# Patch embedding of a small vision tower: patches taken from image strips on the chip, or pixels laid out by the loads

## The edit

The patches are no longer cut, turned and copied on the chip. Each group is loaded by 24 DMAs (2 shifts x 3 channels x 4 rows of patches) into a tile in which a partition is a row of pixels of one channel, in two copies that are shifted against each other by 8 columns; a run in memory is one image row of 64 pixels, 256 bytes. The embedding uses a strided view of this tile as stationary operand: for each of 8 columns j, 96 partitions (3 channels x 16 rows x 2 shifts) by 119 tokens, 16 elements apart. So it takes 8 matmuls with 96 rows in place of 6 with 128. The weights of the embedding are turned to match, in 16 transposes in place of 12. The pixels are loaded twice, 672 KB a group in place of 336 KB. GpSimd's copy, the 8 transposes and ScalarE's two copies of a group are removed. Four of the early loads (w_qkv, scale, w_in, w_out) are issued from ScalarE's queue.

```diff
-STRIPS = PER * CHANNELS * GRID
-CHUNKS = CHANNELS * PATCH * PATCH // 128
+SHIFTS = 2
+COLUMNS = PATCH // SHIFTS
+PIXEL_ROWS = CHANNELS * PATCH
+SLAB = TOKENS * PATCH
...
-        w_tok_raw = sb("w_tok_raw", [HALF, 2, CHUNKS * 128])
-        w_tok = sb("w_tok", [128, CHUNKS, EMBED])
+        w_tok_raw = sb("w_tok_raw", [HALF, 2, PIXEL_ROWS * PATCH])
+        w_tok = sb("w_tok", [SHIFTS * PIXEL_ROWS, COLUMNS, EMBED])
...
-        strips = sb("strips", [STRIPS, 2, PATCH, SIDE])
-        patches = sb("patches", [STRIPS, GRID, PATCH * PATCH])
-        patchT = sb("patchT", [128, CHUNKS, ROWS])
+        pixels = sb("pixels", [SHIFTS * PIXEL_ROWS, 2, PER, SLAB])
...
+        TURNS = COLUMNS // 2
+        LOADS = 16 * SHIFTS * CHANNELS * GRID
...
-            all_strips = a["x"].rearrange("b c (y r) w -> (b c y) (r w)", r=PATCH)
+            by_row = a["x"].rearrange("b c (y r) w -> c r b y w", r=PATCH)
...
-            def load_strips(g, p):
-
-                after(sp, S["strips_cut"], g - 1)
+            def load_pixels(g, p):
+
+                after(sp, S["embedded"], g - 1)
                 first = g * PER if not isinstance(g, int) else min(g * PER, LAST_IMAGE)
-                sp.dma_start(strips[:, p].rearrange("s r w -> s (r w)"),
-                             all_strips[bass.ds(first * CHANNELS * GRID, STRIPS), :]).then_inc(strips_in[p], 16)
+                for shift in range(SHIFTS):
+                    for c in range(CHANNELS):
+                        for y in range(GRID):
+                            to = SHIFTS * PATCH * c
+                            left = PATCH - COLUMNS * shift + SIDE * y
+                            sp.dma_start(pixels[to + shift:to + SHIFTS * PATCH:SHIFTS, p, :, left:left + SIDE],
+                                         by_row[c, :, bass.ds(first, PER), y]).then_inc(pixels_in[p], 16)
 
             load(ld_const, consts[:, :], table)
             load(ld_tok, w_tok_raw[:, :, :], a["L0_tok_W"].rearrange("(k p) n -> p k n", k=2))
             load(ld_tok, start_rows[0:1, :], row(a["L0_tok_b"]))
             load(ld_tok, start_rows[1:2, :], a["cls_tok"].rearrange("a b n -> (a b) n"))
-            load_strips(0, 0)
+            load_pixels(0, 0)
             load(ld_bias, b_o0[:, :], a["L0_attn_b_out"].partition_broadcast(ROWS))
-            load(ld_qkv, w_qkv0[:, :, :], a["L0_attn_w_qkv"].rearrange("(k p) n -> p k n", k=2))
-            load(ld_qkv, scale_b[:, :], a["L0_attn_scale"].partition_broadcast(HALF))
-            load_strips(1, 1)
-            load(ld_ffn, w_in_raw[:, :, :], a["L0_ffn_w_in"].rearrange("(k p) n -> p k n", p=128))
-            load(ld_ffn, w_out_raw[:, :, :], a["L0_ffn_w_out"].rearrange("(k p) n -> p k n", k=2))
+            load_pixels(1, 1)
             load(ld_lin, w_qkv1_raw[:, :, :], a["L1_attn_Wqkv"].rearrange("(k p) n -> p k n", k=2))
...
-                load_strips(2 * pair, 0)
-                load_strips(2 * pair + 1, 1)
-            load_strips(GROUPS - 1, (GROUPS - 1) % 2)
+                load_pixels(2 * pair, 0)
+                load_pixels(2 * pair + 1, 1)
+            load_pixels(GROUPS - 1, (GROUPS - 1) % 2)
...
-            pool.memset(pad_pool[:, :], 0.0)
-            pool.memset(patchT[:, :, :], 0.0)
+            pool.memset(pixels[:, :, :, 0:COLUMNS], 0.0)
...
-            def p_strips(g, p):
-
-                pool.wait_ge(strips_in[p], 16 * (g // 2 + 1) if isinstance(g, int) else 8 * (g - p) + 16)
-                after(pool, S["patches1"], g)
-                pool.tensor_tensor(pad_pool[:, :], pad_pool[:, :], ones[:, 0:1], ALU.mult)
-                pool.tensor_copy(patches[:, :, :].rearrange("p x (r c) -> p x r c", r=PATCH),
-                                 strips[:, p].rearrange("p r (x c) -> p x r c", x=GRID)).then_inc(S["strips_cut"], 1)
...
+            act.dma_start(w_qkv0[:, :, :], a["L0_attn_w_qkv"].rearrange("(k p) n -> p k n", k=2)).then_inc(ld_qkv, 16)
+            act.dma_start(scale_b[:, :], a["L0_attn_scale"].partition_broadcast(HALF)).then_inc(ld_qkv, 16)
+            act.dma_start(w_in_raw[:, :, :], a["L0_ffn_w_in"].rearrange("(k p) n -> p k n", p=128)).then_inc(ld_ffn, 16)
+            act.dma_start(w_out_raw[:, :, :], a["L0_ffn_w_out"].rearrange("(k p) n -> p k n", k=2)).then_inc(ld_ffn, 16)
...
-            for k in range(0, CHUNKS, 2):
-                evac(w_tok[:, k:k + 2, :], (E0 if k % 4 == 0 else E1)[:, 0:2 * EMBED].rearrange("p (k n) -> p k n", k=2), k // 2 + 1)
+            for k in range(0, COLUMNS, 2):
+                evac(w_tok[:, k:k + 2, :], (E0 if k % 4 == 0 else E1)[0:SHIFTS * PIXEL_ROWS, 0:2 * EMBED].rearrange("p (k n) -> p k n", k=2),
+                     k // 2 + 1)
...
-            def a_patchT(n, bank_tile, turned, done_sem):
-
-                def step(g, p):
-                    act.wait_ge(turned, g + 1)
-                    if n == 0:
-                        after(act, S["embedded"], g)
-                    act.copy(patchT[:, n::2, :].rearrange("p c (b t) -> p c b t", t=TOKENS)[:, :, :, 1:TOKENS],
-                             bank_tile[:, 0:STRIPS * GRID].rearrange("p (b c t) -> p c b t", b=PER, c=CHANNELS)) \
-                        .then_inc(done_sem, 1)
-                return step
...
-                if k == 4:
-                    pe.wait_ge(setup_act, 1)
+            for k in range(0, COLUMNS, 2):
+                if k >= 4:
+                    pe.wait_ge(setup_act, k // 2 - 1)
                 for j in range(2):
                     for e in range(2):
-                        last = turn((E0 if k % 4 == 0 else E1)[:, j * EMBED + e * HALF:j * EMBED + (e + 1) * HALF],
-                                    w_tok_raw[:, e, (k + j) * 128:(k + j + 1) * 128], ident[0:HALF, 0:HALF])
+                        by_column = w_tok_raw[:, e, :].rearrange("p (r j) -> p j r", j=COLUMNS)
+                        last = turn((E0 if k % 4 == 0 else E1)[0:SHIFTS * PIXEL_ROWS, j * EMBED + e * HALF:j * EMBED + (e + 1) * HALF],
+                                    by_column[:, k + j], ident[0:HALF, 0:HALF])
                 last.then_inc(setup_turned, 1)
...
-            pe.wait_ge(setup_act, 3)
+            pe.wait_ge(setup_act, TURNS)
+            pe.wait_ge(setup_pool, 1)
...
-            def t_patches(n, bank_tile, freed, done_sem):
-
-                def step(g, p):
-                    pe.wait_ge(S["strips_cut"], g + 1)
-                    after(pe, freed, g)
-                    dst = bank_tile[:, 0:STRIPS * GRID].rearrange("p (s x) -> p s x", x=GRID)
-                    for x in range(GRID):
-                        last = turn(dst[:, :, x], patches[:, x, 128 * n:128 * (n + 1)], ident[0:STRIPS, 0:STRIPS])
-                    last.then_inc(done_sem, 1)
-                return step
-
             def t_embed(g, p):
-                pe.wait_ge(S["patchT0"], g + 1)
-                pe.wait_ge(S["patchT1"], g + 1)
-                for k in range(CHUNKS):
-                    last = pe.matmul(E0[0:ROWS, 0:EMBED], patchT[:, k, :], w_tok[:, k, :], start=k == 0, stop=k == CHUNKS - 1)
+                pe.wait_ge(pixels_in[p], LOADS * (g // 2 + 1) if isinstance(g, int) else LOADS // 2 * (g - p) + LOADS)
+                after(pe, S["qk_copied2"], g)
+                by_column = pixels[:, p].rearrange("r b (t w) -> r w (b t)", w=PATCH)
+                for j in range(COLUMNS):
+                    last = pe.matmul(E0[0:ROWS, 0:EMBED], by_column[:, j], w_tok[:, j, :], start=j == 0, stop=j == COLUMNS - 1)
                 last.then_inc(S["embedded"], 1)
 
             def t_norm0(g, p):
                 pe.wait_ge(S["norm0"], g + 1)
+                after(pe, S["qk_copied1"], g)
                 for k in range(2):
                     last = turn(parts(E1, 2)[0:HALF, k], norm0[:, k * HALF:(k + 1) * HALF], ident[0:ROWS, 0:ROWS])
...
-                (0, t_patches(1, E1, S["qk_copied1"], S["patches1"])), (4, t_num_turn), (2, t_proj0),
-                (0, t_patches(0, E0, S["qk_copied2"], S["patches0"])), (3, t_int_out), (1, t_dots(0)), (0, t_embed),
+                (4, t_num_turn), (2, t_proj0), (3, t_int_out), (1, t_dots(0)), (0, t_embed),
```

More of the change, by code:

```diff
@@ L285, in build @@
         result = sb("result", [ROWS, 2, EMBED])
-        pad_pool = sb("pad_pool", [128, 1])
         pad_act = sb("pad_act", [128, 1])
@@ L301, in build @@
         step_names = """
-            strips_cut patches0 patches1 patchT0 patchT1 embedded h0_copied h0_biased stats0 moments0 spread0 rstd0
+            embedded h0_copied h0_biased stats0 moments0 spread0 rstd0
             norm0 norm0_turned norm0T v_half0 v_half1 v_copied0 v_copied1
@@ L319, in build @@
         RUN = {n: sem("run_" + n) for n in "v_att v_in v_out v_lin v_last p_ffn p_lin p_gate p_head p_last".split()}
-        strips_in = [sem("strips_in0"), sem("strips_in1")]
+        pixels_in = [sem("pixels_in0"), sem("pixels_in1")]
         stored = [sem("stored0"), sem("stored1")]
@@ L432, in _ @@
             for g in range(2, 4):
-                load_strips(g, g % 2)
```

(25 more changed lines are left out.)

## The computation

```python
def _L0_tok_ref(x, W, b):
    ...
    x = x.reshape(B, Cc, gh, p, gw, p)
    x = x.transpose(0, 2, 4, 1, 3, 5)
    patches = x.reshape(B, gh * gw, Cc * p * p)
    return jnp.einsum('blf,ef->ble', patches, W) + b
...
h = _L0_tok_ref(x, L0_tok_W, L0_tok_b)
h = jnp.concatenate([jnp.broadcast_to(cls_tok, (h.shape[0], 1, h.shape[2])), h], axis=1)
h = h + _L0_attn_ref(_layernorm(h, axis=-1), ...)     # 12 heads of 64, top 12 of 17 scores kept
h = h + _L0_ffn_ref(_layernorm(h, axis=-1), ...)      # ternary weights
h = h + _L1_attn_ref(_layernorm(h, axis=-1), ...)     # linear attention, causal, gated
h = h + _L1_ffn_ref(_layernorm(h, axis=-1), ...)
return h
```

## The kernel as it stood

| | before |
|---|---|
| time, median of 3 runs | 706.76 us (705.49 to 708.31) |
| time of the profiled execution | 714.39 us |
| span in the profile | 712.6 us |
| TensorE (PE) busy | 626.2 us, 88% |
| VectorE (DVE) busy | 533.0 us, 75% |
| GpSimd (POOL) busy | 349.8 us, 49% |
| ScalarE (ACT) busy | 252.5 us, 35% |
| DMA | 10082 packets, 14.92 MB |

### Its profile

The page is one execution under the profiler, slowest core; times in us unless marked ns, Lnnn a source line. Parts: engine busy times, 40 slices in busy tenths (PEclk is TensorE's granted clock), DMA queues, the critical chain, the costliest instruction groups (busy, mean ns, idle before and its releaser), DMA issues.

```text
span 712.6 us, 15246 instructions
## 1 busy us (share of the span) xinstructions
PE 626.2 (88%) x5065; PEld 525.9 (74%) x5065; DVE 533.0 (75%) x2148; ACT 252.5 (35%) x640; POOL 349.8 (49%) x884
## 2 busy tenths in 40 slices
PE   4397889999999999999999999999999999878562
PEld 3186767978788788887878778887887887766451
DVE  0607356898988989898898988989898898754432
ACT  2013214534335353443534435353443533232110
POOL 2001003456566465665556656465665556444432
PEclk9958869999999999999999999999999999565555
DMA  8710010000000000000000000000000000000000
GB/s 213 172 39 1 1 40 1 20 21 7 20 7 22 10 21 22 7 19 5 19 24 5 19 5 19 20 10 19 5 0 5 2 7 7 1 7 0 7 1 7
DMA packets 10082, 14.92 MB, mean 21 GB/s; under 512 B 2081, under 2 KB 7426, under 8 KB 9846
## 3 DMA queue, kind: packets, MB, share of 16 engines
q1 hardware_dynamic: 7734, 12.69, 7.0%
q10 hardware_dynamic: 2304, 1.67, 0.8%
HBM read 12.68 MB, written 1.67 MB: 20 GB/s over the span
## 4 chain that ended last, share of the span: by engine, by line
PE 55%; DVE 24%; POOL 8%; issue 7%; ACT 3%; DMA 2%; DVEq 0%; SPq 0%; POOLq 0%; ACTq 0%
PE bank_embed L1196 11%; PE bank_lin L1345 6%; PE bank_embed L1169 5%; DVE kept L708 4%; PE bank_att L1262 4%; PE bank_att L1252 4%; PE bank_att L1075 4%; POOL rstd L476 2%; POOL rstd_h L476 2%; PE bank_lin L1361 2%; PE bank_embed L1184 2%; DMA scale_b<-L_attn_scale 2%; DVE stats L661 2%; DVE top L700 2%; PE bank_embed L1075 2%
## 5 line engine op out<-in xcount | busy, mean ns | idle before, releaser
L1196 PE MATMUL bank_embed<-norm0T,w_qkv 96*128 96x119 f32 x912 | 122.7, 293 | 8.9 <-issue 6.7
L1196 PEld LDWEIGHTS bank_embed<-norm0T,w_qkv 96*128 96x128 f32 x912 | 116.1, 207 | 11.2 <-issue 6.7
L475 POOL TENSOR_TENSOR spread<-moments,gain_eps 119x1 f32<-119x1 f32 x57 | 10.9, 191 | 125.5 <-DVE moments L663 125.5
L1184 PE MATMUL bank_embed<-w_qkv,norm0T 96*119 96x384 f32 x152 | 60.0, 523 | 1.8 <-ACT norm0T L956 1.8
L476 POOL TENSOR_TENSOR rstd<-spread,minus_half 119x1 f32<-119x1 f32 (+1 forms) x95 | 55.4, 583 | 7.4
L523 POOL TENSOR_TENSOR feat_k<-feat_qk,consts 96x238 f32<-96x238 f32 x38 | 23.1, 626 | 73.0 <-DVE feat_qk L823 73.0
L688 DVE TENSOR_REDUCE scores<-bank_att 119x51 f32<-119x357 f32 x76 | 36.5, 521 | 16.2 <-PE bank_att L1222 15.0
L1345 PE MATMUL bank_lin<-feat_qk,feat_k 32*119 32x119 f32 x456 | 46.6, 297 | 1.3 <-DVE weightsT L732 1.3
L1345 PEld LDWEIGHTS bank_lin<-feat_qk,feat_k 32*119 32x119 f32 x456 | 39.0, 199 | 9.3 <-issue 5.0
L1169 PE MATMUL bank_embed<-w_tok,patchT 128*119 128x192 f32 x228 | 45.2, 352 | 0.7 <-ACT patchT L949 0.5
L476 POOL TENSOR_TENSOR rstd_h<-spread_h,minus_half 119x12 f32<-119x12 f32 x19 | 43.3, 2277 | 1.5
(11 more groups left out here) (227 smaller groups left out, 1512.2 us busy)
## 6 DMA issues: line engine op xcount, KB each, us to landing
strips<-x SPq DMA_DIRECT2D x19, 336.0 KB
w_qkv<-L_attn_w_qkv SPq DMA_DIRECT2D x1, 1728.0 KB, 12.1
out<-result ACTq DMA_DIRECT2D x18, 89.2 KB
w_in_raw<-L_ffn_w_in SPq DMA_DIRECT2D x1, 768.0 KB, 17.3
w_tok_raw<-L_tok_W SPq DMA_DIRECT2D x1, 576.0 KB
w_o<-L_attn_w_out SPq DMA_DIRECT2D x1, 576.0 KB
w_qkv_raw<-L_attn_Wqkv SPq DMA_DIRECT2D x1, 432.0 KB
w_out_raw<-L_ffn_w_out SPq DMA_DIRECT2D x1, 384.0 KB, 18.0
```

The costliest lines, as they stand in the source:

```text
L1184: last = pe.matmul((E0, E1)[n][0:ROWS, 0:384], norm0T[:, k, :], w_qkv0[:, k, 2 * INNER + n * 384:2 * INNER + (n + 1) * 384], start=k == 0, ...
L1196: last = pe.matmul(parts((E0, E1, E0)[n], 4)[:, j], w_qkv0[:, k, tile * 128:(tile + 1) * 128], norm0T[:, k, :], start=k == 0, stop=k == 1)
```

## A guess before measuring

The prediction took a load-bound start-up, then a steady chain of waits between a nearly always busy TensorE and VectorE. Its sum was 707 + 8 for the start + about 1 for weight-load risk, likeliest 716 us, range 700 to 738.

## Measured

The edit cost 4.1% of the run time.

| | before | changed |
|---|---|---|
| time, median of 10 runs | 708.42 us | 738.40 us |
| ratio | | 1.0413 (1.0364 to 1.0462) |
| span of the profiled execution | 712.6 us | 745.7 us |
| PE busy | 626.2 us | 642.8 us |
| DVE busy | 533.0 us | 525.7 us |

The changed kernel is 4.1% slower, by 30 us. The profiled execution of it took 747.49 us, 9 us above its median; its rows are used for where the time lies, and the ratio for how much it is.

A forecast was written before the change was run, and what follows sets the result against it.

The forecast's parts named there:

- the issue time of a pixel load: Start-up: about 0.4 us an issue, so 48 pixel loads make some 19 us of queue, less what the moved weights free.
- the rate of the new matmuls: Embedding, steady part: 16 records at the old rate take 2.96 us in place of 2.22 us, 0.74 us more.
- Start-up slip: Start-up, loads ahead of GpSimd's second round: 48 pixel loads queued ahead of g_out delay the start by 8 us.
- a slip by the data: Start-up: 5,376 pixel packets at 40 ns take 13 us, against 3 us for the strips loaded before.
- Steady part: Chain of waits between TensorE and VectorE, per group: 0.73 us saved and 0.74 us added, so no change.
- The cancelling: Per group on the chain: removed transposes give back 0.73 us, the larger embedding costs 0.74 us more.
- such a loss: Embedding's strided stationary operand: 0.25 us a record in place of 0.185, 20 us over 19 groups; chance about 1 in 4.
- about 1: Term of the forecast sum, in us, for the risk that the embedding's weight loads are slower.
- Vanished copies: GpSimd's patch copy and ScalarE's two evacuations hid behind other work, so removing them is worth little.
- Later groups' loads fit in a period: Steady part: 24 issues of 0.4 us, 10 us a group, fit in a period of 30 us.
- The second queue: Start-up: moved weights free part of the first queue; in the case for faster, two queues hide the slip.

## Afterwards

### Why the prediction was wrong

The prediction had the direction, slower, and named both costs, but put 716 us (700 to 738) where 738.4 us were measured. The main cause of the outcome is two separate losses. First, the pixels of the first two groups are 48 DMAs whose issuing holds SyncE's queue for 31.6 us ahead of the weights of the later stages: with the second group's 24 loads put behind those weights the second round of work started 15.9 us sooner and the kernel took 1.0102 times the kernel before, in place of 1.0413. Second, the embedding's stationary operand is read at every sixteenth element: with consecutive elements instead (which embeds other pixels and so only measures the stride) the steady part was 10.5 us shorter and the ratio was 1.0182. With both it was 0.9966; part of that are the four weights on ScalarE's queue, worth 1.0% by themselves in the kernel before. Two terms of the sum failed: the issue time of a pixel load, and the rate of the new matmuls.

- **Start-up slip, forecast 8 us.** The step was right in kind and too small: the second round started 16.7 us later. The mis-sized term is the issue. It was taken as 0.4 us, from a tiny load of 16 elements; a pixel load of 112 runs of 256 bytes takes 0.60 us at the start, and 31.6 / 48 = 0.66 us with the gap to the next, so the 48 held the queue for 31.6 us in place of 19. Against that stands what left the queue: in the kernel before, the moved weights had held it for 10.0 us, of which w_in took 2.60 and w_out 6.62 us. The load that the second round waits for, g_out, was issued at 46.92 us in place of 29.76 us. The prediction set beside this a slip by the data, 13 us of packets against 3 us, and doesn't say how 8 us comes of the two. The data was not the limit: from 18 to 54 us the DMA engines were busy 42 to 47% of the time, and g_out took 6.4 us from its issue to the work that it released, as it did when it was issued at 30.85 us. Nor did a packet of that queue take 40 ns, as was forecast: 9.8% x 16 x 745.7 us / 62672 = 19 ns.
- **The clock after the restart.** The forecast had no term for it. TensorE ran at a granted clock of 0.50 (1.2 GHz) in the 18 us from 54 us on, after idling 15.55 us; but the first 48 records of the second round took 10.56 us, against 10.57 us in the kernel before, which had idled 6.67 us, and 10.57 us with the second group's loads behind the weights, where TensorE hadn't idled at all just ahead of them. So the longer stall is not shown to have cost clock. On the whole way to the fifth embedding the mean granted clock was 0.78 in the changed kernel and 0.83 in the kernel before, in single executions; what that makes of the 7.2 us by which this way grew stays open.
- **Steady part, forecast no change.** The cancelling itself was right: with the stride taken out, 8 matmuls instead of 6 and no transposes, 14 periods took 424.6 us against 426.2 before. The step that failed is "at the same rate 2.96 us": the strided operand took 3.56 us for 16 records, 0.222 us each. The prediction gave such a loss a chance of one in four, with 0.25 us a record and 20 us in all. That is 5 us on average, but its sum has "about 1", so the sum is too low by its own figures. With the 0.73 us of the transposes given back, the cost is 3.56 - 2.22 - 0.73 = 0.61 us a period, 8.5 of the 8.9 us that the 14 periods grew.
- **A page that bore on it.** The Trainium skill, SBUF — State Buffer, Door 1: The DMA port swizzle, says that reads which touch a new 16-byte line each time pay a penalty. The runs agree for a stationary operand: 64 bytes apart the load of 119 columns took 300 ns, consecutive 183 ns.
- **Vanished copies.** GpSimd's and ScalarE's copies were taken as worth little. That agrees with the traces: GpSimd's busy time fell from 349.8 to 327.4 us and ScalarE's from 252.5 to 238.2 us, while the 14 periods grew by just what TensorE's busy time did (9.0 us).
- **Later groups' loads fit in a period.** Right, though not with 10 us: 24 issues of 0.66 us are 16 us of a period of 31 us, and after the first group no embedding waited for pixels.
- **The second queue.** In the sum it stood only as relief for the first. Moved alone, in the kernel before, the four weights made the kernel 1.0% faster (ratio 0.9897), so by an estimate from the two ratios the pixel part costs about 5%, of which this hides one. The Trainium skill, DMA: Bandwidth & Descriptors, Issuing engines are not separate DMA queues, says that issuing from several engines only saves the issuing time, which is usually small beside the transfer. The first half agrees with that run: g_out was issued at 25.27 us in place of 29.76 us, while the embedding's own weights, sharing the DMA engines, were there only at 14.8 us in place of 6.6 us. The second half doesn't hold for the pixel loads: issuing the second group's 24 took 15.34 us, while each landed a median 2.2 us after its issue.

Open: from the nineteenth embedding to the end the kernel with consecutive elements was 4.1 us shorter, of which that embedding is 0.8 us; the rest goes with a mean granted clock of 0.67 in place of 0.65, and no run tells why. What the first group's own 24 loads still cost after the second group's are moved was not tried by itself. They are not the whole reason why the first embedding starts at 23.47 us instead of 13.84 us: with the four weights moved alone, and the patches made as before, it already started at 21.24 us.

### What to carry to other kernels

When a layout change turns one load into many, count the issues on the queue and ask what stands behind them: late weights put the second round off by 16.7 us here although the DMA engines were half idle, and another order of the list took back 15.9 us. A stationary operand read with a stride belongs in the sum at its own load time, so look for a row with that stride or measure it alone; removing transposes paid for two more matmuls, but not for slower loads. And before a low clock is put down to a longer stall, compare the same matmuls in a run without it: here they took 10.57 us with a stall and without.

### What the runs showed of the hardware

- In float32 a stationary operand of 96 rows and 119 columns loaded in 300 ns with elements 64 bytes apart and in 183 ns with consecutive ones; matmuls of 192 columns then followed each other at 0.222 and 0.175 us a record.
- A load of 16 partitions with 7 runs of 256 bytes held SyncE's queue for 0.58 us, and one followed the other every 0.64 to 0.68 us; the small column loads of the weights held it for 0.42 us. Loads of 768 and 384 KB held it for 2.60 and 6.62 us in the kernel before, in 18 us in which the DMA engines were 90% busy.
- The same 48 q/k records took 5.60 us at a granted clock of 1.00 and 10.57 us at 0.50; at 0.50 they ran after 6.67 us of idle time, after 15.92 us, and after none just ahead of them.
